# Two chained cross-attentions on one core: queries stored once as float32 and split into halves where they are loaded

**Profile.** The page is one execution under the profiler, slowest core; times in us unless marked ns, Lnnn a source line. Parts: engine busy times, 40 slices in busy tenths (PEclk is TensorE's granted clock), DMA queues, the critical chain, the costliest instruction groups (busy, mean ns, idle before and its releaser), DMA issues. The chain is left out here.

```text
span 2938.6 us, 62873 instructions
## 1 busy us (share of the span) xinstructions
PE 2781.8 (95%) x24484; PEld 2385.9 (81%) x24484; DVE 1668.9 (57%) x3349; ACT 1601.4 (54%) x3442; POOL 253.8 (9%) x345
## 2 busy tenths in 40 slices
PE   7889999999999999999999969999999998499999
PEld 5777888888888888888888858888888887399998
DVE  4336666666666666666666654545444544366664
ACT  2536666666666666666666653433333333377775
POOL 0000000000000000000000000212121213122221
PEclk8989999999999999999999979999999999699999
DMA  7732212121212121212121013241414130745552
GB/s 249 255 104 51 50 41 55 36 58 33 60 31 60 31 60 31 60 30 60 31 60 42 19 53 115 72 103 37 103 36 104 36 92 15 188 141 159 151 158 68
DMA packets 238292, 230.29 MB, mean 78 GB/s; under 512 B 131284, under 2 KB 197204, under 8 KB 237525
## 3 DMA queue, kind: packets, MB, share of 16 engines
q1 hardware_dynamic: 238038, 226.68, 27.9%
HBM read 176.67 MB, written 49.97 MB: 77 GB/s over the span
## 5 line engine op out<-in xcount | busy, mean ns | idle before, releaser
L1006 DVE TENSOR_REDUCE a_nmax<-a_ps 100x1 f32<-100x722 f32 x512 | 459.4, 903 | 88.2 <-PE a_ps L760 83.4
L897 ACT ACTIVATE a_pr<-a_ps,a_nmax 100x722 f32<-100x722 f32 x512 | 440.3, 861 | 22.5 <-DVE a_nmax L1006 17.3
L742 PE MATMUL a_ps<-wv_hl,a_cT 128*128 128x512 f32 (+1 forms) x1728 | 436.9, 400 | 0.0
L1014 DVE COPY a_pT<-a_ps 128x300 f32<-128x300 f32 x512 | 239.4, 468 | 230.4 <-PE a_ps L773 227.1
L773 PE MATMUL a_ps<-ident,a_pr 100*128 100x100 f32 (+1 forms) x3072 | 360.4, 253 | 8.0 <-ACT a_pr L897 2.7
L742 PEld LDWEIGHTS a_ps<-wv_hl,a_cT 128*128 128x128 f32 (+1 forms) x1728 | 304.0, 182 | 71.7 <-issue 0.3
L773 PEld LDWEIGHTS a_ps<-ident,a_pr 100*128 100x128 f32 (+1 forms) x3072 | 289.7, 138 | 66.2 <-issue 54.5
L888 ACT ACTIVATE a_pT<-a_ps 128x300 f32<-128x300 f32 x512 | 215.9, 422 | 187.4 <-PE a_ps L773 185.3
L1293 PE MATMUL t_ring<-t_zT,t_w 128*128 128x320 f32 x1920 | 294.0, 308 | 0.1
L1293 PEld LDWEIGHTS t_ring<-t_zT,t_w 128*128 128x128 f32 x1920 | 287.4, 187 | 7.5 <-DVE t_zT L1454 0.8
L1299 PE MATMUL t_acc<-t_w,t_h_hl 128*128 128x512 f32 x1200 | 292.0, 395 | 0.0
(11 more groups left out here) (158 smaller groups left out, 3904.4 us busy)
## 6 DMA issues: line engine op xcount, KB each, us to landing
cn<-in_ctx_dram SPq DMA_DIRECT2D x32, 960.0 KB
b_cn<-in_ctx_dram SPq DMA_DIRECT2D x32, 960.0 KB
t_w_raw<-W_scaled SPq DMA_DIRECT2D x80, 256.0 KB, 2.7
queries<-q_q_hl SPq DMA_DIRECT2D x16, 800.0 KB, 6.2
a_qn<-queries SPq DMA_DIRECT2D x64, 200.0 KB, 5.3
a_qn<-queries SPq DMA_DIRECT2D x128, 100.0 KB, 5.5
folded_queries<-t_wide SPq DMA_DIRECT2D x10, 960.0 KB, 12.5
b_tq<-folded_queries SPq DMA_DIRECT2D x64, 150.0 KB
```

The lines of the kernel that those rows point to most:

```text
L742: last = nc.tensor.matmul(out[0:rows_of(t), :], cT[b.par][:, x, k, P * t:P * t + rows_of(t)], keep.wv_hl[:, y, k, :], start=(k, x, y) == ( ...
L897: nc.scalar.activation(pr[:, h % 4, :].rearrange("n (c m) -> n c m", c=2), scores(h % 2), ACT.Exp, bias=nmax[:, b.par, h:h + 1], accum_out ...
L1006: nc.vector.tensor_reduce(nmax[:, b.par, h:h + 1], scores(h % 2), AX.XY, ALU.max, negate=True).then_inc(max_ready, 1)
L1014: nc.vector.tensor_copy(pT[:, (h // 4) % 2, h % 4, 0:TB, :], turned_half(h, 0)[:, 0:AV].rearrange("p (t n) -> p t n", n=N)).then_inc(pT_re ...
```

**Starting point.**

| what | value |
|---|---|
| median of 3 runs | 2947.12 us (2942.35 to 2951.72) |
| profiled execution: its time / its span | 2940.36 us / 2938.6 us |
| mean granted TensorE clock | 0.975 |
| TensorE matmuls busy | 2781.8 us (95%) |
| VectorE busy | 1668.9 us (57%) |
| ScalarE busy | 1601.4 us (54%) |
| HBM read / written | 176.67 MB / 49.97 MB |
| stores `queries<-q_q_hl` | 16 of 800 KB, 6.2 us from issue to landing |
| loads `a_qn<-queries` | 64 of 200 KB and 128 of 100 KB, 5.3 and 5.5 us to landing |

**Reference program.**

```python
q = (x @ Wq + bq).reshape(B, Tx, HEADS, HEAD_DIM).transpose(0, 2, 1, 3)
k = (xf @ Wk + bk).reshape(B, Txf, HEADS, HEAD_DIM).transpose(0, 2, 1, 3)
v = (xf @ Wv + bv).reshape(B, Txf, HEADS, HEAD_DIM).transpose(0, 2, 1, 3)
scores = jnp.einsum('bhqd,bhkd->bhqk', q * SCALE, k)
probs = jax.nn.softmax(scores, axis=-1)
attn = jnp.einsum('bhqk,bhkd->bhqd', probs, v)
...
out = out @ Wo + bo
```

**Change tried.** The query projection stores one float32 copy of the queries, from `q32`, which now has two buffers. Its copy to the high half, its subtraction, and its wait for the stores at the end of the stage are gone. In the first attention SyncE waits for these stores ahead of its first query load, loads three pieces instead of six into the place of the low half, ScalarE copies them into the high half, and VectorE subtracts in place, one instruction of 128x800 each per batch. The store of `b1` moves from the end of the stage to behind the stores of W1.

```diff
@@ queries_phase
-        q32 = s.sb("q_q32", [P, DC, TOK])
-        q_hl = s.sb("q_q_hl", [P, 2, 2, DC, TOK], F32R)
+        s.sb("q_gap", [P, 1024])
+        q32 = s.sb("q_q32", [P, 2, DC, TOK])
-        stores = s.sems("q_stores", 2)
+        stores = keep.q_stored
...
             def store_w1():
...
+                sp.wait_ge(b1_done, DC)
+                sp.dma_start(keep.b1_dram[:], b1[:]).then_inc(w1_stored, 16)
             def store(i):
-                sp.wait_ge(q_lo, (i.n + 1) * DC)
-                for hl in range(2):
-                    sp.dma_start(keep.q_dram[hl, :, bass.ds(i.n * TOK, TOK)].rearrange("(c p) n -> p c n", p=P),
-                                 q_hl[:, i.par, hl].bitcast(F32)).then_inc(stores[i.par], 16)
+                sp.wait_ge(q_ready, (i.n + 1) * DC)
+                sp.dma_start(keep.q_dram[:, bass.ds(i.n * TOK, TOK)].rearrange("(c p) n -> p c n", p=P),
+                             q32[:, i.par]).then_inc(stores[i.par], 16)
...
             store(Batch(STEPS // 2 - 1, 1))
-            sp.wait_ge(b1_done, DC)
-            sp.dma_start(keep.b1_dram[:], b1[:]).then_inc(w1_stored, 16)
             sp.wait_ge(w1_stored, 16 * (DC + 1))
-            for par in range(2):
-                sp.wait_ge(stores[par], 32 * (STEPS // 2))
@@ queries_phase, ScalarE
-                wait(act, stores[i.par], i.pair * 32)
+                wait(act, stores[i.par], i.pair * 16)
                 for c in range(DC):
                     act.wait_ge(q_in_psum, i.n * DC + c + 1)
-                    wait(act, q_lo, (i.n - 1) * DC + c + 1)
-                    nc.scalar.activation(q32[:, c, :], pq[c][:, 0:TOK], ACT.Identity, bias=keep.bqs0[:, c:c + 1],
+                    nc.scalar.activation(q32[:, i.par, c, :], pq[c][:, 0:TOK], ACT.Identity, bias=keep.bqs0[:, c:c + 1],
                                          scale=d.SCALE).then_inc(q_ready, 1)
-                    act.wait_ge(q_ready, i.n * DC + c + 1)
-                    nc.scalar.activation(q_hl[:, i.par, HI, c, :], q32[:, c, :], ACT.Copy).then_inc(q_hi, 1)
@@ queries_phase, VectorE
-                for c in range(DC):
-                    dve.wait_ge(q_hi, i.n * DC + c + 1)
-                    nc.vector.tensor_tensor(q_hl[:, i.par, LO, c, :], q32[:, c, :], q_hl[:, i.par, HI, c, :].bitcast(F32),
-                                            ALU.subtract).then_inc(q_lo, 1)
@@ attention_phase, SyncE
                 wait(sp, scores_done, (b.n - 1) * PAIRS)
-                for hl in range(2):
...
+                if b.n == 0:
+                    for par in range(2):
+                        sp.wait_ge(keep.q_stored[par], 16 * (B // PER_STEP // 2))
+                src = keep.q_dram[:, bass.ds(b.n * N, N)].rearrange("(c p) n -> p c n", p=P)
+                raw = qn[b.par][:, :, LO].bitcast(F32)
+                sp.dma_start(raw[:, 0], src).then_inc(q_loaded[b.par], 16)
+                sp.dma_start(raw[0:64, 1], src[64:P]).then_inc(q_loaded[b.par], 16)
+                sp.dma_start(raw[64:P, 1], src[0:64]).then_inc(q_loaded[b.par], 16)
@@ attention_phase, TensorE, score
-                    pe.wait_ge(q_loaded[b.par], (b.pair + 1) * Q_LOADS)
+                    pe.wait_ge(q_lo, b.n + 1)
@@ attention_phase, ScalarE
+            def queries_hi(b):
...
+                act.wait_ge(q_loaded[b.par], (b.pair + 1) * Q_LOADS)
+                nc.scalar.activation(qn[b.par][:, :, HI], qn[b.par][:, :, LO].bitcast(F32), ACT.Copy).then_inc(q_hi, 1)
...
                 exp(b, 6)
                 exp(b, 7)
+                queries_hi(nxt)
                 value_out(nxt, 1)
@@ attention_phase, VectorE
+            def queries_lo(b):
...
+                dve.wait_ge(q_hi, b.n + 1)
+                nc.vector.tensor_tensor(qn[b.par][:, :, LO], qn[b.par][:, :, LO].bitcast(F32), qn[b.par][:, :, HI].bitcast(F32),
+                                        ALU.subtract).then_inc(q_lo, 1)
...
                 row_max(b, 9)
+                queries_lo(nxt)
                 fill_lo(far, 3)
@@ cross_attention_kernel
-    keep.q_dram = dram("queries", (2, D, tokens))
+    keep.q_dram = dram("queries", (D, tokens))
```

More of the change, by code:

```diff
@@ L366, in queries_phase @@
         b1 = s.sb("q_b1", [1, d.F])
+        s.sb("q_gap", [P, 1024])
+        q32 = s.sb("q_q32", [P, 2, DC, TOK])
         ln_loaded, w1_loaded, w1_scaled, w1_stored = (s.sem(f"q_{n}") for n in ("ln_loaded", "w1_loaded", "w1_scaled", "w1_stored"))
         ln_b_ready, b1_in_psum, b1_done = s.sem("q_ln_b_ready"), s.sem("q_b1_in_psum"), s.sem("q_b1_done")
-        stores = s.sems("q_stores", 2)
+        stores = keep.q_stored
         xT_in_psum, xT_hi, xT_lo = s.sem("q_xT_in_psum"), s.sem("q_xT_hi"), s.sem("q_xT_lo")
-        q_in_psum, q_ready, q_hi, q_lo = (s.sem(f"q_q_{n}") for n in ("in_psum", "ready", "hi", "lo"))
+        q_in_psum, q_ready = s.sem("q_q_in_psum"), s.sem("q_q_ready")
         assert DC * BANK == d.F
@@ L623, in attention_phase @@
         block = ctx.enter_context(nc.Block())
-        Q_LOADS = 6 * 16
+        Q_LOADS = 3 * 16
+        q_hi, q_lo = s.sem("a_q_hi"), s.sem("a_q_lo")
         def wait_values(eng, b, t):
@@ L898, in exp @@
                                      bias=nmax[:, b.par, h:h + 1], accum_out=sums[:, b.par, h:h + 1]).then_inc(exp_done, 1)
+            def queries_hi(b):
+                if not there(b):
+                    return
+                act.wait_ge(q_loaded[b.par], (b.pair + 1) * Q_LOADS)
+                nc.scalar.activation(qn[b.par][:, :, HI], qn[b.par][:, :, LO].bitcast(F32), ACT.Copy).then_inc(q_hi, 1)
             def spread(b, q):
@@ L1982, in cross_attention_kernel @@
         keep.passed = s.sem("passed")
-        keep.attn_stored = s.sems("attn_stored", 2)
+        keep.q_stored, keep.attn_stored = s.sems("q_stored", 2), s.sems("attn_stored", 2)
         keep.t_stored, keep.x1_stored, keep.c_stored = s.sem("t_stored"), s.sem("x1_stored"), s.sem("c_stored")
```

**Predicted.** The prediction took TensorE to bound both stages. From 2947 us it took 6.3 for the gap and 3 for the clock and added 3 for the loop: 2941 us, 8 in 10 between 2930 and 2953.

**Effect.** The kernel needs nearly the same time, 0.18% less.

The changed kernel takes 2942.78 us (median of 22 runs, 2934.56 to 2950.81) against 2947.15 us before (22 runs, 2942.22 to 2954.78). The ratio is 0.9982 with a 95% interval of 0.9973 to 0.9990, so it is 2.9 to 8.0 us faster.

A forecast was written before the change was run, and what follows sets the result against it.

The forecast's parts named there:

- The gap: Between query projection and attention: TensorE's idle time falls from 8.85 us to 2.5 us, 6.3 us saved.
- The clock: Behind the gap: if the short gap keeps the granted clock, some 5 us of slow work return, counted as 3.
- The split in the loop: Attention loop of 32 batches: the copy pushes an eviction, TensorE's transpose may wait 0.1 us a batch, 3 us lost.
- The strongest way to the other side: Attention loop: copy and subtraction each hold up TensorE's chain 0.5 us a batch, 32 us more, ending near 2970 us.
- The sum: Whole kernel: 2947 us, minus 6.3 (gap), minus 3 (clock), plus 3 (loop), about 2941 us.
- TensorE without idle time in the query projection: Query projection: TensorE never idles; removed copy (0.54 us) and subtraction (0.58 us) per chunk hide behind 48 matmuls a step.

**Why the prediction was right, and where two of its terms were wrong.**

**The main cause.** The gain of 0.18% (interval 0.10 to 0.27%) comes for the most part from the wait for the last stores, which left the path at the end of the query projection. TensorE's gap between the two stages was 8.85 us before and 2.48 us after. With everything of the change but the wait put back it was 6.27 us, so the wait alone is worth 3.79 us of gap. With only the wait moved (and the small store of `b1` put earlier), both halves still stored and loaded, it was 3.89 us, and this kernel gained the same 0.18% in total (0.06 to 0.29%). With the wait put back the ratio was 0.9996 (0.9986 to 1.0006), no gain that can be measured. From the start of the last query activation to the first `a_rb` copy, an instruction in the first batch of the attention loop, the traces show 68.6 us before and 63.0 after, 64.3 with only the wait moved and 66.8 with only the rest: the wait is worth 3.8 to 4.3 of the 5.5 us, the rest of the change (a shorter chain ahead of the end, a smaller store) 1.3 to 1.8.

**The gap, forecast at 2.5 us, measured 2.48.** This step held: what remained was one activation (0.59 us), one issue (0.37 us), about 1 us until the next stage's first instruction and 0.45 us from that to TensorE's first transpose. The Trainium skill ("DMA: Bandwidth & Descriptors", "Anatomy of one DMA — SWDGE (gpsimd) path") says of transfers issued from GpSimd that each carries a fixed cost of about 2 us, most of it the receipt of the last byte, on top of its bytes. The traces, with a store issued from SyncE, point the same way: with half the bytes to store and the wait in place it was still 5.17 us from the issue to the next stage's first instruction, where it was 6.57 us before, counted from the first of two issues (171.04 to 177.61).

**The clock, forecast to give back 3 us, gave nothing back.** The prediction took from one earlier pause of about 3 us, over which the granted clock stayed at 1.00, that a gap of 2.5 us would keep it. This step failed: in the trace of the changed kernel the clock was 0.50 from 175 to 180 us, and the first 18 key matmuls took 5.77 us, where they took 4.97 before. In the same execution the earlier pause was followed by a fall too (0.87 from 110 to 120 us). From TensorE's first transpose to the end of these key matmuls it was 12.2 us before and 13.0 after, 0.8 more. In one more execution, with the same code up to there (the kernel in which each batch's copy and subtraction were done twice), the clock was 1.00 from 170 to 175 us, over the same gap of 2.48 us, and fell to 0.66 from 175 to 180, while TensorE had only sparse transposes to do; there it was 11.1 us. So a short gap alone does not keep the clock, and what it keeps varies between executions. The size was about right: with unused matmuls in the pause and among the first sparse transposes the clock stayed at 1.00, the same 18 matmuls took 3.22 us, and from the first transpose to their end it was 9.2 us, 3.1 less than before the change. The Trainium skill ("TensorE: Matmul & The Clock Gate", "What's actually happening") says that the clock follows how busy the array has lately been. The traces agree: the clock fell where a pause and sparse work followed each other, and stayed where both were filled. How much of the fall is the pause's and how much the sparse work's was not tried.

**The split in the loop, forecast to cost 3 us, cost nothing that the traces show.** From first to last copy the loop took 1512.0 us with the split, 1513.0 before and 1511.9 in the kernel with only the wait moved, which has no split. The forecast was that ScalarE's new copy pushes an eviction into whose bank TensorE's next transpose goes, and that the transpose then waits 0.1 us a batch. The eviction was pushed, but the transpose did not wait: the copy took 0.86 us (forecast at most 1.08) and went into ScalarE's idle time, and in batch 0 the eviction was over 0.16 us before the transpose. The room is nearly used up: with the copy and the subtraction done twice in each batch TensorE waited 0.64 us a batch there, the loop took 24.7 us more than with one split, 0.77 us a batch, and the kernel 0.76% more than before. The strongest way to the other side, 0.5 us a batch on TensorE's chain, was thus one more copy and subtraction away.

**The sum** of -6.3 - 3 + 3 was near by luck, because the two wrong terms were equal and opposite. What the traces give instead: TensorE's first transpose of the attention starts 7.0 us earlier, 6.4 from the gap and 0.6 because the last query activation began earlier (168.63 against 169.24 us). That 0.6 is no effect of the change that the runs show: it began at 168.50 with only the wait moved and at 171.61 with copy and subtraction done twice, whose code is the same up to there. The slower key matmuls take 0.8 back, so the lead at the start of the loop is 6.1 us; the loop, about 1 us shorter also in the kernel without a split, makes it 7.1 at its end. The prediction also had TensorE without idle time in the query projection. In the trace before it waits there 4.0 us for loads of x; these waits are 2.3 us after, but 3.7 us with the lighter stores and the wait, so less traffic shows no sure gain there.

**What stays open.** The stage over tokens, the last but one, varies by more than the whole effect: between the same two instructions it took 709.0 us in the trace before and 716.9 to 725.1 in the five others, with TensorE waits of 0 to 12.0 us in all that the profile puts down to nothing. They lie at only two places, at 2075 to 2107 us and at 2225 to 2238 us, about 150 us apart where one trace has both. The code of the stage is unchanged, and whether its length depends on the code ahead of it or on chance was not tried. So the totals, unlike the rows at the stage's end, can hold a part that is not the change's.

**What to carry to other kernels.**

A wait for a store belongs at the first instruction that reads what was stored, not at the end of the stage that wrote it. To find such a wait, look for what releases the next stage's first instruction and at what the engines did just before. Here the bytes and the work that hide behind the bounding engine were worth only what they took off the end of the stage, 1.3 to 1.8 us. Free work is free only up to the slack of the wait that ends next: an added copy of 0.86 us with its subtraction cost nothing, a second pair of the same size 0.77 us a batch. A clock that was kept over one pause in one execution is no evidence for the next pause.

**What the runs showed that was not expected.**

A second copy on ScalarE and a second pass on VectorE, of 0.87 and 0.99 us, cost the loop 0.77 us a batch although ScalarE and VectorE are busy for a little over half of the span. With the same code and the same gap of 2.48 us, the first nine transposes of the attention ran at the full clock in one execution (1.20 us) and at the lower one in another (2.18 us). In the stage over tokens TensorE stood still for 4.5 to 12.0 us in all in five of six traces, with no release that the profile shows. Behind the 4.5 us one the granted clock was 0.50 for the next 5 us (2080 to 2085 us), so one such stop can cost more than its own length.
